# Fused S4D, attention and sign-weight feed-forward on eight cores: a fourth score bank, a table of banks, wo's low halves on VectorE

## The chip, the cores and the metric

The kernel runs as one program on the 8 cores of one Trainium2 chip. Each core takes two of the sixteen sequences and shares nothing with the others. The metric is the device time of the slowest core in microseconds (us), as the median of the runs. Engines in the text: TensorE (PE, matmuls), VectorE (DVE), ScalarE (ACT), GpSimd (POOL) and SyncE (SP), which here only issues DMAs.

## What is computed

```python
h = tok_ref(log_dt, x, B, inv_A_real, A_imag, 1024)   # S4D kernel: 128 tokens x 1024 per sequence
h = concatenate([h, txt], axis=1)                      # 128 + 32 = 160 rows of 1024
h = h + attn(layernorm(h), Wq, Wk, Wv, Wo)             # 32 query heads, 8 key/value heads of 32, rotary, causal
h = h + ffn(layernorm(h), weight, bias, gate_w, in_channel_scale, out_channel_scale)
# ffn: routing = softmax(x @ gate_w.T); (x * (routing @ in_scale)) @ sign(weight).T * (routing @ out_scale) + bias
```

All inputs are float32. The products with Wq, Wk, Wv and Wo are made from 16-bit parts: a weight is scaled by a power of two and split into a high half (float16) and a low half (the rest), the activations likewise, and three matmuls (high x high, high x low, low x high) give one product.

## The kernel before, in words

A core holds activations as 128 channels x 8 blocks x 320 columns (two sequences of 128 tokens and 32 texts). Every engine has its instructions written out in one fixed order; the engines meet at semaphores only. The stages are: the S4D kernel and the tokens (to about 75 us); the first layer norm and the products for queries, keys and values (`qk_product(j)`, 48 matmuls each, j = 4 for the keys, and `v_product(t)`, 24 each); attention; the output projections (`projection(b, m)`, sequence b, block m of 128 output channels, 24 matmuls each, line 703); the second layer norm, the gate and the feed-forward.

Queries and keys are rotated (VectorE `rope`, GpSimd `rotate` and `rope_lo`, ScalarE `rope_hi`) and stacked into `qs` and `ks` by six DMAs per group, on SyncE's queue (`stack(n, j)`), with the four loads of wo between them (`load_o(n)`, 1 MB each, into the tile `raw`). Attention takes its maximum from a first pass: `maxima_scores(kv)` (TensorE, line 573) writes three parts M{kv}0, M{kv}1 and M{kv}t into score banks, VectorE's `maxima(kv)` (line 1420) reduces them, TensorE transposes the maxima of two key heads (`maxima_by_head(j)`), VectorE splits them (`maxima_split(j)`) and SyncE puts them into `qs` as two further rows (`maxima_rows(j)`). The second pass, `scores(n)` (line 608), writes four parts S{n}0 to S{n}3 for each of six groups; ScalarE's `probabilities(n)` (line 974) exponentiates them into `pf`; TensorE's `values(n)` (line 634) makes O{n} and the row sums R{n}; ScalarE's `inverses(n)`, VectorE's `normalised(n)` (line 1437), ScalarE's `attention_hi(n)` and GpSimd's or VectorE's `attention_lo(n)` leave the two halves in `x2`.

PSUM has eight banks of 128 x 512 float32. Banks 4 to 6 (`sa`) hold the score parts in turn, in the order of the list SCORES; banks 0 to 3 (`pj`) hold all other products in turn, the name at place n of USES in bank n modulo 4; bank 7 (`ms`) holds the gram of wo and small totals.

The weights of wo: `gram(3, ...)` (line 448, 64 matmuls) gives the sum of squares, `square_sums`, `total` and `scales` (line 1290) the power of two. Then ScalarE scales `raw` in place and casts it into the high half, a quarter at a time (`high_o(n)`, line 966), and GpSimd takes the difference as the low half (`low_o(n)`, line 1148). The projections wait for all of it (line 772); the first two of them are issued in halves (blocks 0 to 3 of the sum, then 4 to 7), because the attention groups 0 to 2 are complete before groups 3 to 5. The load of wf, which overwrites `raw`, waits for the low halves (line 353); ScalarE takes its sign (line 1025). Behind it in SyncE's queue are the loads of the expert scales (line 358), which VectorE squares and sums (lines 1565 and 1566) between the residuals of sequence 0.

The order of the work around the change is that of the lists of calls: TensorE lines 661 to 700 and 772 to 816, ScalarE 995 to 1022, GpSimd 1157 to 1165, VectorE 1462 to 1500.

Of the kernel before, what the change touches and what calls it, by code (L numbers as in the profile page):

```python
# [47 lines left out]
USES = ("mean0 mean1 var0 var1 qk4a qk4b qk0a qk0b qk1a qk1b qk2a qk2b qk3a qk3b v01 maxT0 v23 maxT1 maxT2 "  # L48
        "O0 R0 O1 R1 maxT3 O2 O3 R3 O4 O5 R5 "
        "o00 o01 o02 o03 o04 o05 o06 o07 o10 o11 o12 o13 o14 o15 o16 o17 "  # L50
        "f00 f01 f02 f03 f04 f05 f06 f07 f10 f11 f12 f13 f14 f15 f16 f17").split()
# [12 lines left out]
def fusion_kernel(nc, D, out_d):  # L64
    with ExitStack() as ctx, ExitStack() as early, ExitStack() as late:
# [3 lines left out]
        def sem(name):  # L69
# [101 lines left out]
        sa = [psum[:, 4 + b, :] for b in range(3)]  # L171
        late_banks = sa
# [8 lines left out]
        grams = {0: psum[:, 5, 0:128], 1: psum[:, 5, 128:256], 2: psum[:, 6, 0:128], 3: ms[:, 0:128]}  # L181
# [15 lines left out]
        hi_kv, lo_k, lo_v, hi_q, lo_q, scaled_o, hi_o, lo_o, sign_done = (  # L197
            sem(n) for n in ("hi_kv", "lo_k", "lo_v", "hi_q", "lo_q", "scaled_o", "hi_o", "lo_o", "sign_done"))
# [5 lines left out]
        sa_full, sa_free = ([sem(f"sa_{n}{b}") for b in range(3)] for n in ("full", "free"))  # L204
# [42 lines left out]
        def place(name):  # L247

            if name in LATE:
                at = LATE.index(name)  # L250
                return late_banks[at % 3], lt_full[at % 3], lt_free[at % 3], at // 3
            at = USES.index(name)
            return pj[at % BANKS], pj_full[at % BANKS], pj_free[at % BANKS], at // BANKS
# [15 lines left out]
        def score_full(eng, name):  # L269

            at = SCORES.index(name)
            eng.wait_ge(sa_full[at % 3], at // 3 + 1)
            return sa[at % 3]

        def score_read(eng, name):

            at = SCORES.index(name)
            eng.wait_ge(sa_free[at % 3], at // 3 + 1)

        def score_free(name):  # L280
            return sa_free[SCORES.index(name) % 3]

        def last_scores(r):
            return len(SCORES[r::3])
# [14 lines left out]
        def _(sp):  # L299
# [53 lines left out]
            sp.wait_ge(lo_o, KB // 2)  # L353
# [12 lines left out]
        def _(pe):  # L366
# [81 lines left out]
            def gram(n, w, first, blocks):  # L448
# [6 lines left out]
                last.then_inc(gram_full, 1)  # L455

            def total(n, col, cols):
                pe.wait_ge(diag_ready, n)
                mm(ms[:, 384 + col:384 + col + cols], avg[:, :], sq[:, col:col + cols], start=True, stop=True).then_inc(tot_full, 1)
# [107 lines left out]
            def score_bank(name):  # L567
                at = SCORES.index(name)
                if at >= 3:
                    pe.wait_ge(sa_free[at % 3], at // 3)  # L570
                return sa[at % 3], sa_full[at % 3]
# [128 lines left out]
            values(5)  # L700


            def projection(b, m, halves=(0, 1)):
                ps, f = bank(f"o{b}{m}") if 0 in halves else place(f"o{b}{m}")[0:2]
                c, x = slice(128 * m, 128 * m + 128), x2[:, :, :, CB[b]]
                for h in halves:
                    if m == 0:

                        pe.wait_ge(at_lo, (3, 5)[h] if b == 0 else (3, 6)[h])
# [4 lines left out]
                if 1 in halves:  # L714
                    last.then_inc(f, 1)
# [986 lines left out]
```

## Time and profile before

| | us |
|---|---|
| median of 3 runs | 273.48 (272.50 to 278.36) |
| the profiled execution: its own time | 271.05 |
| its span (slowest core, core 4) | 269.3 |
| spans of the eight cores | 266.4 to 269.3 |
| TensorE busy, share of the span | 198.9 (74%) |
| VectorE | 176.2 (65%) |
| ScalarE | 122.2 (45%) |
| GpSimd | 98.8 (37%) |

The profile is of one execution, on its slowest core. Busy time is a sum over the span; matmuls overlap in the pipeline, so a busy TensorE is not one at its peak. Attention lies between about 127 and 202 us of the span, the projections between 202 and 234. In the chain that ended last TensorE has 40%, VectorE 27%, ScalarE 14% and issue 9% of the span. The mean granted TensorE clock of core 4 is 0.866 of full speed.

### The profile page before, as it was taken

How to read it: one execution, taken by the hardware profiler on the slowest of the kernel's cores; microseconds unless marked ns; L12 is line 12 of the kernel's file. 1: busy time of each engine (PE TensorE's matmuls, PEld its weight loads, DVE VectorE, ACT ScalarE, POOL GpSimd, SP SyncE). 2: the span in 40 equal slices, each digit the busy share in tenths (PEclk: the TensorE clock that was granted, in tenths of full speed). 3: DMA queues.
4: the chain of work that ended last, by engine and by line, in shares of the span. 5: the costliest groups of instructions: out<-in, count | busy, mean ns of one | idle time of the engine just before them, and what ended most of it. 6: DMA issues, size and time to landing. Idle time of an engine off the chain costs nothing.

```text
span 269.3 us, 5471 instructions; the slowest of 8 cores (266.4 to 269.3 us)
## 1 busy us (share of the span) xinstructions
PE 198.9 (74%) x2310; PEld 141.5 (53%) x2310; DVE 176.2 (65%) x298; ACT 122.2 (45%) x153; POOL 98.8 (37%) x98
## 2 busy tenths in 40 slices
PE   0288848286635089993999966969698999698795
PEld 0122645175522057772678932333437998686695
DVE  4874999757769996831356432455436877787984
ACT  1288726445952690121010089496875851052310
POOL 0588566447320004874131025356422530230100
PEclk9995795757975579998699998688799999999999
DMA  6999400000000000059992000000791000000022
GB/s 174 308 303 302 150 1 2 0 2 2 4 2 0 0 2 0 13 123 234 287 261 76 5 2 0 2 2 1 268 353 37 2 0 2 2 1 24 27 78 73
DMA packets 13375, 21.05 MB, mean 78 GB/s; under 512 B 3595, under 2 KB 12430, under 8 KB 12558
## 3 DMA queue, kind: packets, MB, share of 16 engines
q1 hardware_dynamic: 13350, 20.70, 27.1%
q8 instruction: 18, 0.29, 0.4%
q14 instruction: 7, 0.06, 0.1%
HBM read 16.88 MB, written 1.31 MB: 68 GB/s over the span
## 4 chain that ended last, share of the span: by engine, by line
PE 40%; DVE 27%; ACT 14%; issue 9%; POOL 6%; DMA 3%; SPq 1%; DVEq 0%; POOLq 0%; ACTq 0%
DVE prod L1353 2%; PE psum L711 2%; PE psum L713 2%; PE psum L712 2%; ACT raw L970 2%; POOL att L1141 2%; ACT rawkv L979 2%; PE psum L426 2%; PE psum L533 2%; PE psum L767 2%; PE psum L768 2%; PE psum L534 2%; PE psum L535 2%; DMA qs<-rt 2%; PE psum L641 2%
## 5 line engine op out<-in xcount | busy, mean ns | idle before, releaser
L533 PE MATMUL psum<-x,wqk 128*128 128x320 f16 x80 | 25.2, 315 | 7.5 <-DVE x L1385 7.5
L711 PE MATMUL psum<-x,wo 128*128 128x160 f16 x128 | 26.8, 233 | 1.3 <-DVEq L1454 1.3
L1151 POOL TENSOR_TENSOR wo<-raw,wo 128x2048 f16<-128x2048 f32 x4 | 16.3, 4077 | 29.3 <-ACT wo L972 29.3
L713 PE MATMUL psum<-x,wo 128*128 128x160 f16 x128 | 26.8, 233 | 0.0
L712 PE MATMUL psum<-x,wo 128*128 128x160 f16 x128 | 26.8, 233 | 0.0
L534 PE MATMUL psum<-x,wqk 128*128 128x320 f16 x80 | 25.3, 316 | 0.0
L535 PE MATMUL psum<-x,wqk 128*128 128x320 f16 x80 | 25.1, 314 | 0.0
L1141 POOL TENSOR_TENSOR att<-prod 128x320 f32<-128x320 f32 x5 | 8.4, 1679 | 33.9 <-DVE prod L1412 33.9
L958 ACT ACTIVATE rt<-att 128x640 f16<-128x640 f32 x5 | 3.7, 737 | 36.3 <-POOL att L1142 30.0
L1423 DVE TENSOR_REDUCE mxa<-psum 128x4 f32<-128x512 f32 x16 | 10.4, 686 | 12.6 <-PE psum L586 12.4
L767 PE MATMUL psum<-x,wqk 128*128 128x160 f16 x128 | 18.4, 233 | 0.0
L768 PE MATMUL psum<-x,wqk 128*128 128x160 f16 x128 | 18.4, 233 | 0.0
L1118 POOL TENSOR_TENSOR wo<-lw,wo 128x1024 f32<-128x1024 f32 x5 | 13.9, 2776 | 7.7 <-ACT lw L856 7.7
L979 ACT ACTIVATE rawkv<-psum,fac 128x512 f32<-128x512 f32 x24 | 14.6, 685 | 0.2 <-ACT vv L962 0.2
L533 PEld LDWEIGHTS psum<-x,wqk 128*128 128x128 f16 x80 | 8.3, 103 | 11.4 <-issue 7.8
L711 PEld LDWEIGHTS psum<-x,wo 128*128 128x128 f16 x128 | 12.6, 98 | 2.5 <-DVEq L1454 1.4
L444 PE MATMUL psum<-ident,xf 128*64 128x64 f32 x128 | 6.2, 250 | 9.6 <-ACT h L869 4.9
L767 PEld LDWEIGHTS psum<-x,wqk 128*128 128x128 f16 x128 | 12.5, 98 | 0.6 <-issue 0.5
L621 PE MATMUL psum<-bmask 128*128 128x512 bf16 x16 | 6.6, 412 | 8.2 <-ACT rawkv L979 7.3
L970 ACT ACTIVATE raw<-raw,scale 128x2048 f32<-128x2048 f32 x4 | 8.0, 2004 | 10.1 <-DVE dq L1297 10.1
L712 PEld LDWEIGHTS psum<-x,wo 128*128 128x128 f16 x128 | 12.5, 98 | 0.1
L768 PEld LDWEIGHTS psum<-x,wqk 128*128 128x128 f16 x128 | 12.5, 98 | 0.0
(259 smaller groups left out, 602.5 us busy)
## 6 DMA issues: line engine op xcount, KB each, us to landing
raw<-in_wq SPq DMA_DIRECT2D x1, 4096.0 KB, 18.4
raw<-in_wo SPq DMA_DIRECT2D x4, 1024.0 KB, 8.9
raw<-in_wf SPq DMA_DIRECT2D x1, 4096.0 KB, 16.2
qs<-rt SPq DMA_DIRECT2D x24, 80.0 KB, 6.3
out<-h SPq DMA_DIRECT2D x8, 160.0 KB, 1.9
rawkv<-in_wk SPq DMA_DIRECT2D x1, 1024.0 KB, 8.1
rawkv<-in_wv SPq DMA_DIRECT2D x1, 1024.0 KB, 10.6
grid<-in_grid SPq DMA_DIRECT2D x1, 840.0 KB
```

What stands on the lines that cost most here:

```text
L533: mm(out, w_hi(k), x[:, 0, k, :], start=(k == 0), stop=False)
L534: mm(out, w_hi(k), x[:, 1, k, :], start=False, stop=False)
L535: last = mm(out, w_lo(k), x[:, 0, k, :], start=False, stop=(k == KB - 1))
L711: mm(ps[:, 0:TB], wo[:, 0, k, c], x[:, 0, k, :], start=(k == 0), stop=False)
L712: mm(ps[:, 0:TB], wo[:, 0, k, c], x[:, 1, k, :], start=False, stop=False)
L713: last = mm(ps[:, 0:TB], wo[:, 1, k, c], x[:, 0, k, :], start=False, stop=(k == KB - 1))
L767: mm(ps[:, 0:TB], wf[:, k, c], x2[:, 0, k, CB[b]], start=(k == 0), stop=False)
L768: last = mm(ps[:, 0:TB], wf[:, k, c], x2[:, 1, k, CB[b]], start=False, stop=(k == KB - 1))
L979: A(pf[:, 4 * (n % 2) + g, :], ps, ACT.Exp, scale=fac[:, 0:1]).then_inc(score_free(f"S{n}{g}"), 1)
L1118: gp.tensor_tensor(amp, lw[q % 4], amp, ALU.mult).then_inc(low_ready, 1)
L1141: gp.tensor_tensor(rot[:, n % 2, 0], prod[:, 0], prod[:, 1], ALU.subtract)
L1151: gp.tensor_tensor(wo[:, 1, k], raw[:, k, :], wo[:, 0, k], ALU.subtract).then_inc(lo_o, 1)
```

## The change

It has five parts.

1. Bank 7 becomes the fourth score bank; the score parts go around four banks instead of three. The gram of wo and its total go to bank 0 instead, under the name `gram3`. The later total of the experts' squares stays in bank 7 and waits for the last score.
2. USES becomes a table: each of the banks 0 to 3 has its own list of names.
3. ScalarE scales and casts wo in one pass (`high_o`); three of the four quarters stand ahead of `v_copy(2)` and the first probabilities, the fourth between the first and second. The low halves move from GpSimd (4 operations of 128x2048) to VectorE (8 operations of 128x1024, with the scale applied in the same operation), spread between its other work. The load of wf waits for the eighth of them.
4. TensorE's order: the last query product and `v_product(0)` move ahead, the gram of wo stands ahead of `maxima_scores(3)`, the total directly behind it; on VectorE the sum of squares and the scales move ahead of `maxima(3)`.
5. The blocks 0, 1 and 2 of sequence 0's projection share one bank, `first`: their first halves and then their second halves are issued behind `values(5)`, and VectorE reads all three in one operation.

```diff
-USES = ("mean0 mean1 var0 var1 qk4a qk4b qk0a qk0b qk1a qk1b qk2a qk2b qk3a qk3b v01 maxT0 v23 maxT1 maxT2 "
-        "O0 R0 O1 R1 maxT3 O2 O3 R3 O4 O5 R5 "
...
+REST = [f"o0{m}" for m in range(3, 8)] + [f"o1{m}" for m in range(8)] + [f"f{b}{m}" for b in range(2) for m in range(8)]
+USES = [early.split() + REST[at::4] for early, at in (
+    ("mean0 qk4a qk1a qk3a gram3 O0 O2 first", 1), ("mean1 qk4b qk1b qk3b v23 R0 maxT3 O4", 0),
+    ("var0 qk0a qk2a v01 maxT1 O1 O3 O5", 2), ("var1 qk0b qk2b maxT0 maxT2 R1 R3 R5", 3))]
...
-        sa = [psum[:, 4 + b, :] for b in range(3)]
-        late_banks = sa
+        sa = [psum[:, 4 + b, :] for b in range(BANKS)]
+        late_banks = sa[0:3]
...
-            sp.wait_ge(lo_o, KB // 2)
+            sp.wait_ge(lo_o, KB)
             sp.dma_start(raw[:, :, :], D["wf"]).then_inc(ld_f, 16)
...
             qk_product(4)
-            for j in range(3):
+            for j in range(4):
                 qk_product(j)
             maxima_scores(0)
-            qk_product(3)
+            v_product(0)
             maxima_scores(1)
-            v_product(0)
-            maxima_scores(2)
             v_product(1)
             maxima_by_head(0)
+            maxima_scores(2)
+            pe.wait_ge(ld_o, 64)
+            gram(3, raw[:, :, :], 0, 8, bank("gram3")[1])
             maxima_scores(3)
-            pe.wait_ge(ld_o, 64)
-            gram(3, raw[:, :, :], 0, 8)
+            total(3, 3, 1, pj[0])
             v_product(2)
             maxima_by_head(1)
-            total(3, 3, 1)
             v_product(3)
             maxima_scores(4)
...
+            def first_projections(half):
+
+                ps, f = place("first")[0:2] if half else bank("first")
+                pe.wait_ge(at_lo, (3, 5)[half])
+                pe.wait_ge(lo_o, (4, 8)[half])
+                for m in range(3):
+                    c, x, o = slice(128 * m, 128 * m + 128), x2[:, :, :, CB[0]], ps[:, TB * m:TB * m + TB]
+                    for k in range(KB)[HALVES[half]]:
+                        mm(o, wo[:, 0, k, c], x[:, 0, k, :], start=(m == k == 0), stop=False, skip_group_check=True)
+                        mm(o, wo[:, 0, k, c], x[:, 1, k, :], start=False, stop=False, skip_group_check=True)
+                        last = mm(o, wo[:, 1, k, c], x[:, 0, k, :], start=False, stop=(m == 2 and k == KB - 1), skip_group_check=True)
+                if half:
+                    last.then_inc(f, 1)
...
-            pe.wait_ge(lo_o, KB // 2)
-            projection(0, 0, [0])
-            projection(0, 1, [0])
-            projection(0, 0, [1])
-            projection(0, 1, [1])
-            for m in range(2, KB):
+            values(5)
+            first_projections(0)
+            first_projections(1)
+            for m in range(3, KB):
                 projection(0, m)
             pe.wait_ge(diag_ready, 4)
+            pe.wait_ge(sa_free[3], last_scores(3))
...
-                A(raw[:, k, :], raw[:, k, :], ACT.Copy, scale=scale[:, 3:4]).then_inc(scaled_o, 1)
-                act.wait_ge(scaled_o, n + 1)
-                A(wo[:, 0, k], raw[:, k, :], ACT.Copy).then_inc(hi_o, 1)
+                A(wo[:, 0, k], raw[:, k, :], ACT.Copy, scale=scale[:, 3:4]).then_inc(hi_o, 1)
...
             high_o(0)
+            high_o(1)
+            high_o(2)
             v_copy(2)
             act.wait_ge(fac_ready, 1)
             probabilities(0)
-            high_o(1)
+            high_o(3)
             probabilities(1)
             inverses(0)
-            high_o(2)
             probabilities(2)
-            high_o(3)
...
-            for n in range(KB // 2):
-                low_o(n)
             for n in range(4):
                 attention_lo(n)
...
+            def low_o(k):
+                dve.wait_ge(hi_o, k // 2 + 1)
+                v.scalar_tensor_tensor(wo[:, 1, k], raw[:, k, :], scale[:, 3:4], wo[:, 0, k], ALU.mult, ALU.subtract).then_inc(lo_o, 1)
...
             maxima_split(0)
+            square_sums(slice(3, 4), 3)
+            scales(2, slice(3, 4), WBITS, pj[0])
+            dve.wait_ge(scale_ready, 2)
+            v.sem_inc(free("gram3"), 1)
+            v.tensor_scalar(fac[:, 1:2], dq[:, 1:2], dq[:, 3:4], -1.0, ALU.mult, ALU.mult).then_inc(fac_ready, 1)
             maxima(3)
             queries_of_texts(3)
-            square_sums(slice(3, 4), 3)
             maxima_split(1)
-            scales(2, slice(3, 4), WBITS)
...
+            low_o(0)
             maxima(4)
+            low_o(1)
+            low_o(2)
             maxima(5)
             maxima_split(2)
+            low_o(3)
             maxima(6)
+            low_o(4)
             dve.wait_ge(rope_ready, QKB)
             normalised(0)
             maxima(7)
             maxima_split(3)
+            low_o(5)
             normalised(1)
+            low_o(6)
             normalised(2)
+            low_o(7)
             normalised(3)
             normalised(4)
             attention_lo(4)
...
-            residual(0, 0)
-            residual(0, 1)
-            residual(0, 2)
+            ps = full(dve, "first")
+            v.scalar_tensor_tensor(h2[:, 0:3, CB[0]], blocks_of(ps, THIRDS[0]), fac[:, 1:2], h2[:, 0:3, CB[0]], ALU.mult, ALU.add).then_inc(free("first"), 1)
             residual(0, 3)
```

## Rows read from the trace of the kernel before

**Rows 1.** Stretches of core 4: busy us (instructions) by engine, clock, DMA share, GB/s.
```profile
165.00:175.00 10.00, 7.61 (x44) 2.78 (x45) 3.02 (x7) 6.20 (x8) 4.07 (x1) 0.66 0.01 1
175.00:185.00 10.00, 7.42 (x70) 3.29 (x73) 4.36 (x9) 9.90 (x11) 5.10 (x2) 0.83 0.01 2
```

**Rows 2.** The chain that ended last, stretch 140 to 210: start, us, what.
```profile
155.65 2.01 ACT raw L970
...
160.25 2.42 ACT rawkv L979 x4
162.68 1.90 ACT raw L970
...
173.93 1.90 ACT raw L970
```

**Rows 3.** Waits of 120 to 210 us: in total, times, longest.
```profile
ACT raw L970 <- DVE dq L1297: 10.1, 1, 10.1
```

**Rows 4.** TensorE in order of time: start, us, operation, idle before it.
```profile
127.31 0.58 PE L584 MATMUL psum<-bmask 128*128 128x512 bf16 x1 [4.39 <-DMA qs<-rt]
...
146.24 3.83 PE L454 MATMUL psum<-raw 128*128 128x128 bf16 x64
...
167.14 0.61 PE L621 MATMUL psum<-bmask 128*128 128x512 bf16 x1 [2.52 <-ACT rawkv L979]
...
168.96 1.94 PE L641 MATMUL psum<-rawkv,vv 128*32 128x512 f32 x8
...
194.02 1.06 PE L641 MATMUL psum<-rawkv,vv 128*32 128x512 f32 x8
...
202.03 0.24 PE L711 MATMUL psum<-x,wo 128*128 128x160 f16 x1
...
206.87 0.24 PE L711 MATMUL psum<-x,wo 128*128 128x160 f16 x1 [1.25 <-DVEq L1454]
...
216.84 0.32 PE L780 MATMUL psum<-sq,avg 128*128 128x2 f32 x2
```

**Rows 5.** ScalarE in order of time.
```profile
159.50 0.58 ACT L962 ACTIVATE vv<-psum 128x512 f32<-128x512 f32 x1
...
172.67 0.60 ACT L987 ACTIVATE att<-psum 128x512 f32<-128x512 f32 x1 [3.77 <-PE psum L645]
...
197.17 2.41 ACT L979 ACTIVATE rawkv<-psum,fac 128x512 f32<-128x512 f32 x4
...
207.33 7.01 ACT L1025 ACTIVATE wqk<-raw 128x8192 f16<-128x8192 f32 x1
```

**Rows 6.** VectorE by line and shape: busy, mean ns.
```profile
L1423 DVE TENSOR_REDUCE mxa<-psum 128x4 f32<-128x512 f32 x16 | 10.4, 686 | 12.6 <-PE psum L586 12.4
L1302 DVE SCALAR_TENSOR_TENSOR wqk<-raw,scale,wqk 128x2048 f16<-128x2048 f32 x4 | 9.8, 2495 | 0.0
...
L1256 DVE SCALAR_TENSOR_TENSOR prod<-prod,psum 128x1024 f32<-128x1024 f32 x1 | 1.2, 1220 | 0.0
```

**Rows 7.** VectorE in order of time.
```profile
32.64 3.04 DVE L1319 TENSOR_TENSOR wo<-lw,wo 128x1024 f32<-128x1024 f32 x1 [0.22 <-DVE lw L1256]
...
175.15 0.68 DVE L1445 TENSOR_TENSOR att<-psum,att 128x512 f32<-128x512 f32 x1
...
210.70 2.27 DVE L1565 TENSOR_TENSOR att<-qs 8x2048 f32<-8x2048 f32 x1
```

**Rows 8.** The page's groups: the low halves on GpSimd.
```profile
L1151 POOL TENSOR_TENSOR wo<-raw,wo 128x2048 f16<-128x2048 f32 x4 | 16.3, 4077 | 29.3 <-ACT wo L972 29.3
```

**Rows 9.** Short stretches: the DMA share falls when wo has landed.
```profile
140.00:141.00 1.00, 1.00 (x11) 0.90 (x10) 0.40 (x2) 0.74 (x1) 0.17 (x1) 1.00 0.91 377
141.00:142.00 1.00, 1.00 (x15) 0.75 (x14) 0.34 (x1) 0.00 (x0) 0.98 (x1) 1.00 0.13 41
```

**Rows 10.** SyncE's queue: the load of wf.
```profile
188.22 0.41 SPq L354 DMA_DIRECT2D raw<-in_wf  x1
```

**Rows 11.** The page's DMA issues: KB each, us from issue to landing.
```profile
raw<-in_wf SPq DMA_DIRECT2D x1, 4096.0 KB, 16.2
```

More of the change, by code:

```diff
@@ L203, in fusion_kernel @@
         lt_full, lt_free = ([sem(f"late_{n}{b}") for b in range(3)] for n in ("full", "free"))
-        sa_full, sa_free = ([sem(f"sa_{n}{b}") for b in range(3)] for n in ("full", "free"))
+        sa_full, sa_free = ([sem(f"sa_{n}{b}") for b in range(BANKS)] for n in ("full", "free"))
         stacked, token_rows, text_rows = [sem(f"stacked{n}") for n in range(QKB)], [sem(f"token_rows{j}") for j in range(4)], [sem(f"text_rows{j}") for j in range(4)]
@@ L251, in place @@
                 return late_banks[at % 3], lt_full[at % 3], lt_free[at % 3], at // 3
-            at = USES.index(name)
-            return pj[at % BANKS], pj_full[at % BANKS], pj_free[at % BANKS], at // BANKS
+            if name in ("o00", "o01", "o02"):
+                name = "first"
+            b = [name in uses for uses in USES].index(True)
+            return pj[b], pj_full[b], pj_free[b], USES[b].index(name)
         def full(eng, name):
@@ L446, in turned, with gram @@
                 last.then_inc(by_channel, 1)
-            def gram(n, w, first, blocks):
+            def gram(n, w, first, blocks, f=gram_full):
                 hi = w.bitcast(BF16).rearrange("p k (n two) -> p k n two", two=2)[:, :, :, 1]
@@ L454, in gram, with total @@
                     last = mm(grams[n], block_, block_, start=(i == 0), stop=(i == len(todo) - 1))
-                last.then_inc(gram_full, 1)
-            def total(n, col, cols):
+                last.then_inc(f, 1)
+            def total(n, col, cols, area=ms):
                 pe.wait_ge(diag_ready, n)
-                mm(ms[:, 384 + col:384 + col + cols], avg[:, :], sq[:, col:col + cols], start=True, stop=True).then_inc(tot_full, 1)
+                mm(area[:, 384 + col:384 + col + cols], avg[:, :], sq[:, col:col + cols], start=True, stop=True).then_inc(tot_full, 1)
             pe.wait_ge(stat_ready, 1)
@@ L568, in score_bank @@
                 at = SCORES.index(name)
[L569 to L571 removed]
+                if at >= BANKS:
+                    pe.wait_ge(sa_free[at % BANKS], at // BANKS)
+                return sa[at % BANKS], sa_full[at % BANKS]
             def maxima_scores(kv):
@@ L699, in _, with projection @@
             values(4)
-            values(5)
-            def projection(b, m, halves=(0, 1)):
-                ps, f = bank(f"o{b}{m}") if 0 in halves else place(f"o{b}{m}")[0:2]
+            def first_projections(half):
[9 more added lines that the diff above has]
+                if half:
+                    last.then_inc(f, 1)
+            def projection(b, m):
+                ps, f = bank(f"o{b}{m}")
                 c, x = slice(128 * m, 128 * m + 128), x2[:, :, :, CB[b]]
-                for h in halves:
-                    if m == 0:
-                        pe.wait_ge(at_lo, (3, 5)[h] if b == 0 else (3, 6)[h])
+                for h in range(2):
+                    if b == 1 and m == h == 0:
+                        pe.wait_ge(at_lo, 6)
                     for k in range(KB)[HALVES[h]]:
@@ L713, in projection @@
                         last = mm(ps[:, 0:TB], wo[:, 1, k, c], x[:, 0, k, :], start=False, stop=(k == KB - 1))
-                if 1 in halves:
-                    last.then_inc(f, 1)
+                last.then_inc(f, 1)
             def mean(b):
@@ L1146, in rope_lo @@
                 gp.tensor_tensor(rt[:, n % 2, :, 1, :], rot[:, n % 2], rt[:, n % 2, :, 0, :], ALU.subtract).then_inc(rope_ready, 1)
-            def low_o(n):
-                k = slice(2 * n, 2 * n + 2)
-                pool.wait_ge(hi_o, n + 1)
-                gp.tensor_tensor(wo[:, 1, k], raw[:, k, :], wo[:, 0, k], ALU.subtract).then_inc(lo_o, 1)
             def attention_lo(n):
@@ L1161, in _ @@
             rope_lo(4)
-            for n in range(KB // 2):
-                low_o(n)
             for n in range(4):
                 attention_lo(n)
-            for r in range(3):
+            for r in range(BANKS):
                 pool.wait_ge(sa_full[r], last_scores(r))
@@ L1280, in square_sums @@
             def square_sums(cols, n):
-                dve.wait_ge(gram_full, cols.stop)
+                if cols.start == 3:
+                    full(dve, "gram3")
+                else:
+                    dve.wait_ge(gram_full, cols.stop)
                 count = cols.stop - cols.start
```

24 lines of the change are left out of this document (10 added, 14 removed).

## The prediction, made before the changed kernel ran

> **What bounds the kernel now.** I read the time slices first, then the chain that ended last, then each engine's order of time around the change. Up to about 127 us and from 208 us on the change touches next to nothing; between them lies attention, and there no engine is full. In two of its stretches TensorE is busy 7.6 and 7.4 us of 10, at granted clocks of 0.66 and 0.83 [rows 1]. What sets the pace is a ring of engines that wait for each other in a fixed order, and the chain shows ScalarE in it again and again: its pass over `raw` for wo starts at 155.65, stands ahead of the second and the third probabilities at 162.68 and 173.93, and takes 1.9 to 2.0 us each time [rows 2]. Before the first of them ScalarE sits idle for 10.1 us, for wo's scale [rows 3]. TensorE stands still 4.39 us ahead of M0's scores, for the stacked queries, and 2.52 us for a score bank that ScalarE has to read; both times it then runs at the lower of its two clocks (1.2 GHz, against 2.4), as an eightfold value product of 1.94 us against 1.06 shows [rows 4].
>
> **The front: queries first.** The last query product (48 matmuls) now stands ahead of M0's scores. It needs nothing late, so it fills the 4.39 us and keeps the clock up; M0 follows at about 129.3 instead of 127.31, and all that came behind the product comes earlier. By the durations of the same steps before, TensorE is through M2's scores near 138, where before it had passed M3 at 146.24 [rows 4]. The next step is the gram of wo, and it needs the load: the DMA share falls from 0.91 to 0.13 at 141 us [rows 9], and SyncE's issues of the load do not move. So the gram starts at 141.2 instead of 146.24, a gain of **5.0**. TensorE has then waited 3 us. Between a drop (after 2.52 us) and none I take a drop: the 3.83 us gram [rows 4] costs 3.8 at the full clock, 7.7 at the lower throughout; I take 5.9, **2.1** more than before, for the lower clock has not lasted longer than 5 or 6 us after the stalls of 2.52 and 4.39.
>
> **Scale of wo.** Before, the gram ended at 150.07 and ScalarE began at 155.65, with two value products, the transposes of the maxima and the split of them in between: 5.6 us. Now the sum of squares (about 0.6) runs beside M3's scores (1.1), then the total and the four small scale operations (0.9): 2.1 us. Gain **3.5**. ScalarE starts on wo at 155.65 - 5.0 + 2.1 - 3.5 = **149.2**.
>
> **ScalarE's half of wo.** Four passes of 1.9 to 2.0 us fall away, 7.8 us in all, since the scale now rides on the cast. But three casts, not one pair, stand ahead of the first probabilities: 3 x 1.95 and the copy of the values, 0.6 [rows 5], so these start at 149.2 + 6.5 = 155.7 instead of 160.25 [rows 2]. Gain there 4.5.
>
> **VectorE's half.** GpSimd loses 4 x 4.08 = 16.3 us [rows 8], on no path by itself, as it idled. VectorE gains eight operations of 128x1024. The same form with 128x2048 took 2.50 us, so 1.25 by half; one 128x1024 of that operation took 1.22 [rows 6]. I take 1.2, 9.6 us in all. The upper bound is the 3.04 us of a two-input operation of that size while GpSimd worked [rows 7]; the lower is nothing, where it falls into idle time. All eight stand in VectorE's queue ahead of something that TensorE waits for, so I step through it. A `maxima` is 2 x 0.69 [rows 6] and a short one, 1.7 together; a split 1.6; a `normalised` 2.2, three of the kind that starts at 175.15 [rows 7].
>
> **Stepping through the ring.** Four score banks let three M parts or four S parts be written while the previous one is read. M4 ends at 155.2, S0 at 156.9, its probabilities at 158.1. low_o(1), low_o(2) and maxima(5) end at 160.5, so the last banks of S1 are written then, and its probabilities end near 162.5. With values(0) at the lower clock, inverses(0) starts near 165.5, where before it was 172.67 [rows 5]: 7 ahead. From there VectorE carries the chain: maxima(6), low_o(4), normalised(0) to 170; maxima(7) 171.7; split 173.8; low_o(5) and normalised(1) 177.2; low_o(6) and normalised(2) 179.7; low_o(7) 181. ScalarE's probabilities(3) run from 177.9, (4) from 180.7, (5) from 184.3, where before the last began at 197.17 [rows 5]: 13 ahead. They gained because before, ScalarE alone had 3.9 us of wo ahead of probabilities(1) and (2) each, and again ahead of attention_hi(0).
>
> **The first projections.** values(5) now stands ahead of them, as before in effect: it ends near 188.7, and the first half projection starts there, not at 202.03 [rows 4]. 36 matmuls instead of 24 run before the second half's `at_lo`, ready by about 190.4; the first half ends at 191.2, so nothing waits. Before, the third projection stood 1.25 us for the bank of O4 [rows 4]; the common bank was freed long ago, so this goes: **1.25** more. The last matmul that stood at 216.84 [rows 4] would come about 14.6 earlier. One read of 480 columns takes the place of three reads of 160, some 0.5 us off VectorE, hidden.
>
> **What is late next.** The load of wf waits for the eighth low half, near 181, where before it was issued at 188.22 [rows 10]: only 7 earlier, while the projections come 14 earlier. SyncE then issues the experts' loads behind it. It landed 16.2 us after its issue [rows 11], so now near 197.2; VectorE asks for the experts near 195.4 (before: 210.70 [rows 7]) and waits 1.8 us, then squares and sums them for 4.5, to 201.7. TensorE has four banks of projections to fill until 202.1, so that just fits. The sign pass of 7.01 us [rows 5] then runs 197 to 204, some 10 us ahead of its use. The four score banks take bank 7; the later `ms` total waits for the last scores, long read. Everything behind shifts as one. **Sum:** 13.3 + 1.25 = 14.6, less 1.1 for some thirty semaphore hops that my steps round away: 13.5. The profiled execution took 271.05 (span 269.3), 2.4 under the median of the three; it would go to 257.5, and the median from 273.48 to **260.0**.
>
> **A rule weighed.** A two-input VectorE operation took 3.04 us beside GpSimd and 1.22 alone [rows 6, 7]. The Trainium skill, "SBUF — State Buffer", section "Who interferes with whom", says that a VectorE instruction with two inputs in SBUF contends with a GpSimd instruction that reads SBUF. By that rule, the trace agrees; it speaks against putting the low halves on VectorE, and gives the first rival.
>
> **Rivals.** (1) *VectorE's queue is dearer than stepped.* GpSimd still has four low halves of attention; if each meets a low half of wo, and four of the eight cost 3.04, that is 4 x 1.8 = 7.3 us on VectorE's chain: 267.3; with half of it 263.6. For it: from 166 on VectorE is the chain. Against it: GpSimd is idle most of that time. 263.5 to 268: chance 0.21. (2) *The gain comes to rest on the wf load.* If low_o(7) is late or the transfer takes 22 to 26 us instead of 16.2 [rows 11], the experts land at 203 to 207, VectorE stalls in front of residual(0,4), and 6 to 10 of the 13.5 go: 266 to 271. Chance 0.12, most of it above 268. (3) *TensorE's clock*, the one that ends slower. The stage keeps stalls, at other places. If the lower clock held through all of it, the two stretches would need 7.61 x 0.66/0.5 = 10.0 and 7.42 x 0.83/0.5 = 12.3 us of TensorE alone [rows 1], 22.3 for 20; over the 58 us from 144 to 202 that is 6.5 us more than before: 280. It decides once the mean clock there is below about 0.6. Against it: stalls get shorter, the busy share rises. Chance 0.05. (4) *The table of banks or the wider queue order costs what it gains*, so that attention is as long as before: 272 to 275, 0.03. That the change does not do what it says is excluded for the casts; four passes are gone from the text.
>
> **How the numbers follow.** Forecast 0.59: 255.5 to 263.5, the low end without the two clock drops (2.1 and 1.9 less). All cases: faster 0.80 = 0.59 + 0.19 + a little of (2); same 0.14; slower 0.06. Two per cent (5.5 us, to 268.0) is what this measurement can tell from no change. The range for 8 in 10 goes from 255.5 to 268.5.
>
> **What would show it.** Right: the first wo cast near 149, ScalarE's wo lines four of 1.9 us; the gram at 141 with a stall ahead of it; low halves at 1.2 us; probabilities(5) near 184; first projection near 189 with no stall behind it; wf issued near 181; the end of the projections 13 to 15 us earlier and the rest unchanged in length. Wrong: low halves of 2 us and more; VectorE idle between its maxima, TensorE waiting for ScalarE as before; a stall for the experts' load; lower clock through the attention.

## The result, and the profile after

The changed kernel takes **265.06 us** (median of 4 runs, 264.13 to 265.75) against 273.21 us for the kernel before; the ratio is 0.9732, 95% interval 0.9686 to 0.9778. It is faster by 8.2 us where 13.5 us were forecast. The profiled execution took 264.92 us, its span is 262.8 us on core 1. (Executions in which the cores of one die ran at a lower clock are left out of all comparisons.)

The spans of the two profiled executions differ by less than the medians: 269.3 - 262.8 = 6.5 us. The execution profiled before, at 271.05 us, lay 2.2 us under the median of 273.21; the one profiled now is at its median.

The page of the changed kernel, the engines' totals and the granted clock:

```profile
PE 197.7 (75%) x2310; PEld 143.9 (55%) x2310; DVE 186.1 (71%) x304; ACT 115.0 (44%) x149; POOL 81.2 (31%) x94
...
PEclk9999997759765558999997799998899979999999
```

ScalarE lost 7.2 us, GpSimd 17.6, VectorE gained 9.9: the edit did what it says. Now the steps, in TensorE's order of time (start, us, operation, idle before it):

```profile
130.25 0.38 PE L586 MATMUL psum<-bmask 128*128 128x512 bf16 x1
...
145.02 5.25 PE L456 MATMUL psum<-raw 128*128 128x128 bf16 x64 [5.70 <-DMA raw<-in_wo]
```

M0 follows the last query product with no wait and at the full clock (0.38 us, against 0.58 in [rows 4]). But then TensorE stands still for 5.70 us for the load of wo, and the gram starts at 145.02, hardly earlier than before (146.24). ScalarE and VectorE in order of time:

```profile
152.30 5.79 ACT L980 ACTIVATE wo<-raw,scale 128x2048 f16<-128x2048 f32 x3 [13.85 <-DVE dq L1301]
...
159.20 2.43 ACT L987 ACTIVATE rawkv<-psum,fac 128x512 f32<-128x512 f32 x4 [0.63 <-PE psum L624]
...
188.21 2.41 ACT L987 ACTIVATE rawkv<-psum,fac 128x512 f32<-128x512 f32 x4
```

```profile
156.79 1.28 DVE L1468 SCALAR_TENSOR_TENSOR wo<-raw,scale,wo 128x1024 f16<-128x1024 f32 x1 [0.16 <-DVE mt L1437]
...
182.39 0.93 DVE L1455 SCALAR_TENSOR_TENSOR att<-att 128x256 f32<-128x256 f32 x1
...
203.96 2.28 DVE L1581 TENSOR_TENSOR att<-qs 8x2048 f32<-8x2048 f32 x1 [4.11 <-DMA qs<-in_we]
```

The first probabilities start at 159.20, one microsecond earlier than in [rows 2]; the last end at 190.62, nine earlier than in [rows 5] (197.17 + 2.41). So the gain arises *between* them. A low half takes 1.28 us, eight times. Behind attention VectorE waits 4.11 us for the experts' loads, which [rows 7] do not show. In two stretches of attention VectorE is now the nearly full engine, with 9.23 and 8.88 us of 10 (the columns are TensorE, its weight loads, VectorE, ScalarE, GpSimd, then the clock), and TensorE's clock is up from 0.66 and 0.83 [rows 1]:

```profile
165.00:175.00 10.00, 7.71 (x84) 3.89 (x77) 9.23 (x15) 6.43 (x11) 1.16 (x1) 1.00 0.02 3
175.00:185.00 10.00, 7.34 (x84) 4.10 (x86) 8.88 (x13) 4.93 (x10) 2.41 (x2) 0.86 0.01 3
```

The chain that ended last (start, us, what) now passes through both loads:

```profile
134.28 10.70 DMA raw<-in_wo
...
195.13 8.81 DMA qs<-in_we
203.96 2.29 DVE att L1581
```

The second wait does not end with VectorE. TensorE runs out of work behind it, and when it goes on with the experts' total, its granted clock falls to 0.50 until about 213 us:

```profile
208.60 0.38 PE L790 MATMUL psum<-sq,avg 128*128 128x2 f32 x2 [2.20 <-DVE sq L1582]
...
210.00:211.00 1.00, 1.00 (x10) 1.00 (x9) 0.58 (x4) 0.56 (x1) 0.64 (x2) 0.50 0.00 0
```

From this total to the centring of sequence 0's second norm (line 1363) it takes 4.35 us (208.60 to 212.95); before, at the full clock, it took 2.70 (216.84 [rows 4] to 219.54).

One core misleads here, so the comparisons below rest on the mean over the eight cores of one profiled execution: when the gram starts and how long TensorE idled ahead of it, when ScalarE starts on wo, when the first probabilities start and the last end, when the squares of the experts start, and the span. "Stretch" is last end less first start, from the numbers before rounding. The times are medians, that of the kernel before over all three chips used; ratios to the kernel before, with their intervals, stand in the text. "Changed, again", "hold stack", "load early" and "wf in quarters" ran on one chip, "old wo split", "three banks" and "values first" on a second, the last four rows on a third; the kernel before took 272.65, 272.24 (a single execution) and 272.32 us on them. The two rows of the changed kernel differ by 0.5 us up to the last probabilities, by 1.1 and 1.3 in the next two columns and not at all in the stretch; differences of that size say little.

| kernel | gram (idle) | wo on ScalarE | first prob. | last prob. | stretch | experts | span | time |
|---|---|---|---|---|---|---|---|---|
| before | 145.3 (0) | 154.7 | 159.3 | 198.1 | 38.8 | 209.2 | 267.8 | 272.4 |
| changed | 143.8 (5.0) | 151.4 | 158.3 | 189.9 | 31.6 | 202.1 | 260.2 | 265.1 |
| changed, again | 143.3 (5.1) | 150.9 | 157.8 | 189.4 | 31.6 | 201.0 | 258.9 | 264.9 |
| hold stack | 141.2 (2.8) | 148.5 | 155.4 | 187.3 | 31.8 | 198.6 | 256.7 | 262.6 |
| load early | 139.5 (1.4) | 147.3 | 154.8 | 186.6 | 31.8 | 197.8 | 256.1 | 261.8 |
| wf in quarters | 142.8 (4.6) | 150.6 | 157.5 | 189.3 | 31.8 | 198.4 | 257.3 | 261.2 |
| old wo split | 143.4 (4.9) | 151.2 | 158.1 | 193.3 | 35.2 | 202.5 | 261.4 | 264.8 |
| three banks | 143.1 (5.1) | 150.8 | 158.1 | 191.5 | 33.4 | 202.3 | 260.7 | 265.0 |
| values first | 143.8 (0.2) | 149.7 | 156.1 | 189.0 | 32.9 | 201.2 | 259.5 | 263.8 |
| quarters, old split | 143.0 (4.7) | 150.7 | 157.6 | 192.8 | 35.1 | 201.9 | 260.9 | 264.5 |
| quarters, three banks | 143.0 (4.9) | 150.7 | 158.0 | 191.3 | 33.2 | 200.9 | 259.6 | 264.0 |
| quarters, both old | 143.2 (5.2) | 151.0 | 158.3 | 197.1 | 38.8 | 206.7 | 265.4 | 270.4 |
| combined | 140.6 (0.2) | 147.5 | 156.0 | 188.0 | 32.0 | 197.1 | 256.1 | 261.5 |

### The profile page after: what moved, and what is told of

Same layout as the page of the kernel before. It is cut to its first block, busy times and chain, and to the rows that moved or that the text cites. A ratio compares the mean times of both kernels' runs of the same rounds, so it can differ in the third digit from the quotient of the medians.

```text
span 262.8 us, 5475 instructions; the slowest of 8 cores (257.0 to 262.8 us)
## 1 busy us (share of the span) xinstructions
PE 197.7 (75%) x2310; PEld 143.9 (55%) x2310; DVE 186.1 (71%) x304; ACT 115.0 (44%) x149; POOL 81.2 (31%) x94
## 4 chain that ended last, share of the span: by engine, by line
PE 34%; DVE 33%; issue 12%; DMA 8%; ACT 5%; POOL 5%; SPq 2%; DVEq 0%; POOLq 0%
DMA raw<-in_wo 4%; PE psum L535 4%; PE psum L536 4%; PE psum L537 4%; DMA qs<-in_we 3%; PE psum L428 3%; DVE prod L1357 2%; PE psum L408 2%; PE psum L779 2%; PE psum L778 2%; PE psum L456 2%; DVE g L1272 2%; DVE wo L1468 2%; DVE mxa L1427 2%; DVE gt L1273 2%
## 5 line engine op out<-in xcount | busy, mean ns | idle before, releaser
L723 PE MATMUL psum<-x,wo 128*128 128x160 f16 x104 | 22.6, 239 | 0.2 <-DVE h L1576 0.2
L724 PE MATMUL psum<-x,wo 128*128 128x160 f16 x104 | 22.5, 239 | 0.0
L725 PE MATMUL psum<-x,wo 128*128 128x160 f16 x104 | 22.5, 238 | 0.0
L1158 POOL TENSOR_TENSOR x<-att,x 128x512 f16<-128x512 f32 (+1 forms) x4 | 5.5, 1368 | 48.8 <-ACT x L1001 48.8
L980 ACT ACTIVATE wo<-raw,scale 128x2048 f16<-128x2048 f32 x4 | 7.8, 1998 | 13.9 <-DVE dq L1301 13.9
L456 PE MATMUL psum<-raw 128*128 128x128 bf16 x128 | 9.1, 238 | 5.7 <-DMA raw<-in_wo 5.7
L428 PE MATMUL psum<-wo,g 128*32 128x64 f32 x256 | 11.3, 272 | 1.9 <-issue 1.9
L428 PE MATMUL psum<-wo,gt 128*32 128x64 f32 x256 | 11.3, 271 | 1.4 <-issue 1.4
L456 PEld LDWEIGHTS psum<-raw 128*128 128x128 bf16 x128 | 8.8, 107 | 6.1 <-DMA raw<-in_wo 5.8
## 6 DMA issues: line engine op xcount, KB each, us to landing
raw<-in_wq SPq DMA_DIRECT2D x1, 4096.0 KB, 18.3
raw<-in_wf SPq DMA_DIRECT2D x1, 4096.0 KB, 16.8
```

The source lines that it names most:

```text
L428: last = mm(by_steps[q % 2][r:r + 32, h // 4, :], part[:, gr % 2, LH * (q % 2) + h, :, :].rearrange("p i c -> p (i c)"), ampL[:, LH * q + ...
L456: last = mm(grams[n], block_, block_, start=(i == 0), stop=(i == len(todo) - 1))
L723: mm(ps[:, 0:TB], wo[:, 0, k, c], x[:, 0, k, :], start=(k == 0), stop=False)
L724: mm(ps[:, 0:TB], wo[:, 0, k, c], x[:, 1, k, :], start=False, stop=False)
L725: last = mm(ps[:, 0:TB], wo[:, 1, k, c], x[:, 0, k, :], start=False, stop=(k == KB - 1))
```

## Experiments 1: the late load of wo

**The changed kernel again**, on the chip of "hold stack", "load early" and "wf in quarters".

> The changed kernel itself once more, as the yardstick on this chip for the other three. Both theories: 8 us (3%) under the kernel before, 264 to 266 us. By the profile after, the gram of wo starts 4 to 6 us after TensorE is ready for it, and VectorE waits 3 to 4 us for the experts' loads.

Measured: 264.9 us (264.4 to 267.0), ratio to before 0.9733 (0.9669 to 0.9796).

**Hold the last stacking.**

```diff
             load_o(3)
+            sp.wait_ge(ld_o, 64)
             stack(4, 3)
```

> SyncE waits for the whole of wo before it issues the last six stacking DMAs. Theory A: these DMAs, which the change brought forward from 142 us to 137 us, now share the queues with the last quarter of wo and hold it up; then the gram of wo starts at 140.5 to 141.5 us instead of 142.5 to 145 us, and the time falls by 2 to 3 us, or by less where the projections wait for the experts anyway. Rival B: the load of wo ends when it does because of what was ahead of it in the queues and of the other cores at the memory; then the gram starts at 142.5 to 145 us as before and the time stays within 0.5 us, or grows by up to 1 us, since the last queries come later.

Measured: 262.6 us, ratio 0.963 (0.9579 to 0.9681), 2.3 us under the changed kernel; its longest execution (263.95) is shorter than the shortest of the changed kernel again (264.4). The gram starts 2.1 us earlier, as theory A has it: from the issue of wo's fourth quarter to the gram it is now 9.0 us on the mean core, against 10.9. With that the mean core has the forecast's start (141.2) and its wait (2.8 us, forecast 3). The slowest core of that run is later:

```profile
142.49 5.09 PE L457 MATMUL psum<-raw 128*128 128x128 bf16 x64 [2.81 <-DMA raw<-in_wo]
```

Here the load ends at about 142.4 with no stacking behind it. So the collision explains the lateness of the mean core, and not the differences between the cores.

**The fourth quarter of wo earlier.**

```diff
             load_o(2)
-            stack(3, 2)
             load_o(3)
+            stack(3, 2)
             stack(4, 3)
```

> The fourth quarter of wo is issued directly behind the third, ahead of the stacking of queries 2, so at 128 us instead of 133 us. Theory A and B both: the bytes of wo that stand behind slow small packets are fewer; the gram starts 2 to 4 us earlier, at 139 to 142 us. If the start of the gram sets the pace of all that follows, the end comes 2 to 3 us earlier; if instead the stacked queries 2, now 2 to 3 us later, or the experts' loads at the end set it, the time stays within 0.5 us.

Measured: 261.8 us, ratio 0.9601 (0.9565 to 0.9636), 3.1 us under the changed kernel; the gram starts 3.9 us earlier, and ScalarE's first cast, the first and the last probabilities come 3.6, 3.0 and 2.7 us earlier. The start of the gram sets the pace of all behind it.

**The value products into the wait.**

```diff
             maxima_scores(2)
+            v_product(2)
+            v_product(3)
             pe.wait_ge(ld_o, 64)
             gram(3, raw[:, :, :], 0, 8, bank("gram3")[1])
             maxima_scores(3)
             total(3, 3, 1, pj[0])
-            v_product(2)
             maxima_by_head(1)
-            v_product(3)
```

> The last two value products (2 x 2.6 us) stand ahead of the gram of wo, in the place where TensorE waits for the load. Theory: the late load is what holds the changed kernel back, in two ways: the gram is late, and the value products that could fill the wait stand behind it. Then the wait of 4.4 to 6 us goes to under 1, the gram starts at the same time, M4 and the first scores come 4 to 5 us earlier, the first probabilities are held by ScalarE's three casts instead of by the scores and start 0 to 1 us earlier than now, and the time falls by 0.5 to 2 us. Rival: the first scores set the pace of all that follows; then it falls by 4 to 5 us.

Measured: 263.8 us, about 1 us under the changed kernel, and little more than its executions differ among themselves (263.8 to 265.1 against 264.4 to 267.0). The wait is gone (0.2 us), the gram starts when it did, and the first probabilities start 1.7 us earlier, but the last end only 0.4 us earlier: the stretch grew by 1.3. So 5.2 us of work out of TensorE's way bought 1, and the early gram 3. With no wait ahead of it the gram runs at the full clock, so ScalarE's first cast comes 5.9 us behind its start instead of 7.6. In these three experiments the time follows this cast: it comes 2.4, 3.6 and 1.2 us earlier, and the time is 2.3, 3.1 and 1.1 us shorter. What counts is when ScalarE gets the scale, not when TensorE is free.

**M0 ahead of the last query product**, as before the change.

```diff
-            for j in range(4):
+            for j in range(3):
                 qk_product(j)
             maxima_scores(0)
+            qk_product(3)
             v_product(0)
```

> The changed kernel with the scores M0 ahead of the last query product, as before the change. Theory: the product's 6.5 us ahead of M0 filled TensorE's 4.4 us of idle time, but TensorE then waits for wo's load some 5 us later; so the order gives nothing as long as that load is late: M0 is at 128 us again, TensorE idles there and runs at its lower clock, the gram starts at the same 142.5 to 145 us with hardly a wait ahead of it, and the time stays within 1 us of the changed kernel's 265. The last stacking DMAs come later than in the changed kernel, behind VectorE's rotation, so by the collision that the held-stack run showed the gram could even start 1 to 2 us earlier. Rival: the order is worth what was forecast for it, and taking it back costs 3 to 5 us.

Only one execution counts, with 263.8 us, so the time is told with reserve. On the mean of cores 2 to 7 of the trace (granted clocks of 0.874 to 0.9) the gram starts at 144.5, with no wait at all, and the last probabilities end at 189.5. So far as this shows, the new order of the front gave nothing: what it saved ahead of M0 was waited for again ahead of the gram. The earlier gram that the expectation held possible did not show.

## Experiments 2: the experts' loads

**wf in four quarters**, each behind its own low halves.

```diff
-            for j in range(4):
-                maxima_rows(j)
-            sp.wait_ge(lo_o, KB)
-            sp.dma_start(raw[:, :, :], D["wf"]).then_inc(ld_f, 16)
+            def load_f(n):
+                k = slice(2 * n, 2 * n + 2)
+                sp.wait_ge(lo_o, 2 * n + 2)
+                sp.dma_start(raw[:, k, :], D["wf"][:, k, :]).then_inc(ld_f, 16)
+            maxima_rows(0)
+            maxima_rows(1)
+            load_f(0)
+            maxima_rows(2)
+            load_f(1)
+            maxima_rows(3)
+            load_f(2)
+            load_f(3)
...
-            act.wait_ge(ld_f, 16)
+            act.wait_ge(ld_f, 64)
```

> wf is loaded in four quarters, each as soon as the low halves of that quarter of wo are made, instead of whole behind the eighth. Theory C: behind the changed attention the projections wait for the experts' loads, which stand behind wf in the queue; then VectorE's wait for them (4.1 us) disappears, the squares of the experts start at 198.5 to 200 us instead of 201 to 204 us, and the time falls by 2 to 3 us. Rival D: that wait is covered by the four banks of projections that TensorE still fills; then the time stays within 0.5 us.

Measured: 261.2 us, ratio 0.9576 (0.9541 to 0.9611), 3.7 us under the changed kernel, with attention as it was (stretch 31.8). SyncE's queue and VectorE's first use of the experts, on the slowest core of that run:

```profile
161.28 0.33 SPq L355 DMA_DIRECT2D raw<-in_wf  x1
```

```profile
200.39 2.52 DVE L1589 TENSOR_TENSOR att<-qs 8x2048 f32<-8x2048 f32 x1
```

The first quarter is on its way at 161 instead of 185 us, and no idle time is named ahead of the experts' squares: Theory C, and a little more than the 2 to 3 us expected. More, because TensorE's clock now stays up where it fell behind the wait in the changed kernel. The total has no wait ahead of it, and the centring follows 2.69 us later, at 209.55:

```profile
206.86 0.32 PE L798 MATMUL psum<-sq,avg 128*128 128x2 f32 x2
```

From the last probabilities to the centring it is 18.3 us on every core here, and 22.3 on the slowest core of the changed kernel: the wait and the clock cost 4.0 us there. On the mean core they cost 1.4 us in one execution of the changed kernel and 2.0 in the other, as VectorE's wait is as short as 1.0 us on some cores; the time goes by the slowest. The experts' own loads are issued at 194.93 here and at 194.32 in the changed kernel, so it is not their issue that became earlier. They no longer travel beside wf: here the DMA share is 0 from 190 to 192 us, there it is 0.46 or more from 188 to 201.

## Experiments 3: what of the change brought the gain

**wo's old split** (ScalarE scales in place and casts, GpSimd makes the low halves, all in their old places):

```diff
-                A(wo[:, 0, k], raw[:, k, :], ACT.Copy, scale=scale[:, 3:4]).then_inc(hi_o, 1)
+                A(raw[:, k, :], raw[:, k, :], ACT.Copy, scale=scale[:, 3:4]).then_inc(scaled_o, 1)
+                act.wait_ge(scaled_o, n + 1)
+                A(wo[:, 0, k], raw[:, k, :], ACT.Copy).then_inc(hi_o, 1)
...
+                gp.tensor_tensor(wo[:, 1, k], raw[:, k, :], wo[:, 0, k], ALU.subtract).then_inc(lo_o, 1)
```

> The changed kernel with wo split as before: ScalarE scales a quarter in place and casts it, GpSimd makes four low halves of 128x2048, in the old places of the order. Theory: the split is the larger part of the gain between the first and the last probabilities (38.2 us before, 31.6 us after): the three pairs of passes between the probabilities come back, 3 x 3.9 less the single 1.95 us, partly beside other waits, so the stretch grows by 5 to 7 us and the time by 4 to 7 us, to 269 to 272 us. Rival: the fourth score bank and the order alone already gave the stretch its length; then the time grows by under 2 us.

**Three score banks** (the turn over `sa` has length 3; the final total has no wait):

```diff
-        sa = [psum[:, 4 + b, :] for b in range(BANKS)]
+        SB = 3
+        sa = [psum[:, 4 + b, :] for b in range(SB)]
```

> The changed kernel with three score banks in turn instead of four; bank 7 is left to the small total at the end. Theory: TensorE again waits for ScalarE or VectorE to read a bank at each of the fourteen score groups; four or five of the waits of 0.5 to 2 us lie on the chain, so the time grows by 2 to 4 us over the changed kernel (265), to 267 to 269 us. Rival: with VectorE's queue as the chain of the stage a bank more is worth nothing, and the time stays within 0.7 us.

Measured: 264.8 and 265.0 us. By the time alone, both parts of the change would be worth nothing, as the two rivals have it and against both theories. The table says otherwise: the stretch grew by 3.6 (5 to 7 were expected) and 1.8 us, the last probabilities end 3.9 and 2.1 us later, yet the experts' squares start only 1.5 and 1.3 us later, for these wait for a transfer. Theory and measurement part at the end of attention. With the old split wf is issued at 182.4 us on the mean core, 1.5 us *earlier* than in the changed kernel, since it waits for GpSimd's last low half and not for VectorE's, and no core waits for the experts any more. The wait, and the fall of the clock behind it, hid what attention had lost on the slowest core; the mean span does show a part, 261.4 and 260.7 against 258.9 us. That was put to the test by taking the wait away first.

**Quarters with the old split.** Both diffs together, and quarter n of wf waits for GpSimd's low half n:

```diff
-                sp.wait_ge(lo_o, 2 * n + 2)
+                sp.wait_ge(lo_o, n + 1)
```

> The quartered load of wf (261.2 us) with wo's old split on ScalarE and GpSimd. Theory: taking the old split back cost nothing in the changed kernel (265.1 against 264.9 us) only because the projections then waited for the experts' loads anyway; attention itself was 4 us longer (last probabilities at 193.3 against 189.4 us, mean of the cores). Here, with that wait gone, the 4 us must show: 264.5 to 266 us. Rival: the old split is as good; then the time stays within 1 us of 261.2.

Measured: 264.5 us, ratio 0.9701 (0.9641 to 0.9762), 3.3 us over the quarters alone; stretch 35.1. (The quarters alone ran on another chip; by the ratios to the kernel before it is 3.4 us.)

**Quarters with three banks**, both diffs as above.

> The quartered load of wf (261.2 us) with three score banks. Theory: the fourth bank shortens attention by some 2 us (last probabilities at 191.5 us with three, 189.4 us with four), hidden in the changed kernel by the wait for the experts' loads; here it shows: 262.5 to 264 us. Rival: a bank more is worth nothing: within 0.7 us of 261.2.

Measured: 264.0 us, ratio 0.9693 (0.9641 to 0.9745), 2.8 us over (3.2 by the ratios); stretch 33.2.

**Quarters with both old**, all three diffs.

> The quartered load of wf with both the old split and three score banks: of the change, the order ahead of the probabilities and the common bank of the first projections are left. Theory: the split and the bank are worth 4 and 2 us, added up or less where both take away the same wait: 266 to 268 us. Rival: either alone is enough to keep the ring of engines going; then both together cost much more than the sum of the two, 270 us or over.

Measured: 270.4 us, ratio 0.9945 (0.9911 to 0.9979), **9.2 us** over the quarters alone (10 by the ratios), more than 3.3 + 2.8. The stretch is 38.8 us, that of the kernel before to a tenth. So the new split of wo and the fourth bank are the whole of the 7.2 us that attention lost, and each takes away part of what the other would have to: the bank is worth 3.7 us of the stretch with the old split and 1.5 with the new. The rival ("much more than the sum", 270 us or over) is what came. What within the new split counts, the cast in one pass, its place ahead of the probabilities or the low halves on VectorE, was not tried one by one. Who waits for whom between 155 and 200 us, on the slowest core with both old:

```profile
DVE mxa L1445 <- PE psum L598: 8.3, 5, 3.1
DVE mt L1454 <- PE psum L617: 7.5, 3, 4.9
...
PE psum L633 <- ACT rawkv L998: 5.6, 3, 2.5
```

and of the changed kernel, 155 to 195 us:

```profile
DVE mt L1436 <- PE psum L607: 2.5, 3, 1.2
PE psum L627 <- ACT rawkv L987: 1.9, 1, 1.9
```

With both old, TensorE waits for score banks that ScalarE has to read, and VectorE waits for TensorE's maxima. Over 155 to 197 us TensorE's waits for ScalarE's probabilities (lines of PE, all score parts) come to 8.2 us on the mean core with both old, 6.2 with the old split alone, 2.9 with three banks alone and 2.1 with neither. So the new split takes away most of them, since ScalarE is then not late, and the bank is worth more the later ScalarE is.

**All three helpful edits**: wf in quarters, the fourth quarter of wo early, one value product ahead of the gram. To the diffs of the quarters and of the early load comes:

```diff
             maxima_scores(2)
+            v_product(2)
             pe.wait_ge(ld_o, 64)
             gram(3, raw[:, :, :], 0, 8, bank("gram3")[1])
             maxima_scores(3)
             total(3, 3, 1, pj[0])
-            v_product(2)
             maxima_by_head(1)
```

> Three edits on the changed kernel: wf in quarters, the fourth quarter of wo issued directly behind the third, and the third value product ahead of the gram of wo. Theory: each removes one of the things that held the changed kernel back, the late load (3.1 us alone), the wait for the experts' loads (3.7 us alone) and what is left of TensorE's wait for wo. The gram starts at 140 to 142.5 us with under 1 us of wait, the first probabilities at 153.5 to 155 us, the experts' squares start at 194 to 196 us, and the time is 257 to 259 us. Rival: the first two overlap, since the early load was already partly hidden behind the experts' wait or the other way around; then it is 260 to 261 us.

Measured: 261.5 us, ratio 0.9596 (0.9536 to 0.9656): no better than the quarters alone at 261.2, against the theory and half a microsecond above the rival's range. The gram does start at 140.6 with hardly a wait (0.2 us), but then TensorE waits elsewhere. On the slowest core:

```profile
149.37 0.38 PE L469 MATMUL psum<-sq,avg 128*128 128x1 f32 x2 [1.87 <-DVE sq L1299]
152.56 0.58 PE L613 MATMUL psum<-ident,mxa 128*8 128x128 f32 x2 [2.81 <-DVE mxb L1437]
```

VectorE is behind there, and the first probabilities start 8.4 us after ScalarE's first cast (6.9 in the changed kernel). The trace names what VectorE waited for, the stacked queries 2, which now come behind all of wo:

```profile
145.13 0.29 DVE L1430 COPY qb<-qs 96x512 f16<-96x512 f16 x1 [8.30 <-DMA qs<-rt]
```

In the changed kernel this copy starts at 141.60. Here the maxima behind it keep VectorE busy until 148.6, so the sums of squares start at 148.71, though the gram is through at 146.43. The early load alone has such a wait too (7.58 us on core 1), but its gram ends at 148.15 there and the squares follow at 148.47. So the value product moved ahead lets the gram end 1.7 us sooner, and the squares come no sooner. A second part is the slowest core: the mean span is 256.1 us against 257.3 with the quarters alone, the largest 259.6 against 259.3. The best time is that of the quarters, 11 us under the kernel before.

## Why the prediction was right, and where its steps were off

The sign, the place of the gain and the range for 8 in 10 (255.5 to 268.5) were right; the size was off by 5.1 us. The main case's own range, 255.5 to 263.5, was missed: 265.06 lies in the band of rival 1, whose mechanism did not come. Nor is the miss really as small as 5.1. The prediction worked from one trace and added its gain to the median, as if the changed kernel's profiled execution would again lie 2.4 us under its median; it lay 0.1 under. On the spans of the slowest cores the gain is 6.5 us. Of the 14.6 that the prediction added up, the front took away 3.9, the wait for the experts' loads 2.4, and the clock behind it 1.65: some 6.6 are left.

- **The front.** M0 with no stall and the full clock: right. *Failed:* "SyncE's issues of the load do not move. So the gram starts at 141.2". It started at 145.02, 3.8 later. The load of wo and the stacking DMAs go through SyncE's one queue, and the step had moved six of these up from 142.44 (core 4 before) to 138.29 (core 1 after), into the transfer; the prediction left them out. Holding them back brought the mean core to 141.2, 2.1 us earlier. The rest is in the reading: [rows 9] are one core's, and the cores differ. On core 1 the fourth quarter was issued at 134.28, on core 4 before at 133.13, and on core 2 of the kernel before at 130.91, where it had ended by 138:

```profile
138.00:139.00 1.00, 1.00 (x12) 0.90 (x10) 0.87 (x3) 0.34 (x1) 0.63 (x1) 1.00 0.00 0
```

- **The clock drop** at the gram: 5.25 us measured, 5.9 taken. Right in kind; the granted clock was 0.50 from 145 to 148 us and 1.00 from 149 on.
- **Scale of wo and first probabilities.** From the gram's start to ScalarE's first cast 7.3 us (forecast 8.0), from there to the probabilities 6.9 (6.5). Right.
- **The ring.** From first to last probabilities 31.4 us on core 1, forecast 31.0, before 39.3. Right, and shown by undoing its two parts. What was not foreseen is that the parts overlap: the prediction gave the gain to ScalarE's passes and only let the bank allow it; the bank alone carries 1.5 us of the stretch, and 3.7 where the split is the old one.
- **Low halves** at 1.28 us against 1.2 taken. Rival 1, GpSimd in their way, fell: the only two-input operation of VectorE in attention that grew is the 0.93 us shown above (0.43 for the same at 192.69), beside a GpSimd operation that ran from 181.32 to 183.03. The Trainium skill, "SBUF — State Buffer", section "Who interferes with whom", says that a VectorE instruction with two inputs in SBUF contends with a GpSimd instruction that reads SBUF. That was seen there, and it cost VectorE 0.5 us, not 7. GpSimd's low halves of attention met those of wo only twice, at 181.32 and 184.30; both times VectorE's had begun first and took its 1.28 or 1.29 us, and the delay was GpSimd's (1.71 us at 181.32, 1.16 for the same shape at 173.57). The prediction had also compared unlike things: its 1.22 us operation reads one input from PSUM, its 3.04 us one reads both from SBUF. The 2.50 us for 128x2048 [rows 6], from which it took the 1.25, reads both from SBUF.
- **First projections.** They follow values(5) with no wait, at 192.61 (forecast 188.7, the front's 3.9 us later); the 1.25 us is gone, as forecast. From the last probabilities to the centring the kernel before took 20.0 us on the mean core, and the quarters 18.3; how much of this difference the common bank gave was not tried.
- **The experts' loads.** *Failed:* forecast as a wait of 1.8 us that "just fits" and costs nothing; it was 4.11 us, and behind it TensorE ran out of work for 2.20 us. wf was issued at 185.24 instead of 181, and landed 16.8 us later; the experts' loads, issued at 194.32, landed 1.9 us behind it. The total came at 208.60 against 216.84 [rows 4], 8.2 us earlier instead of 14.6. Then comes what the prediction left out: the clock fell to 0.50 behind this wait, and the way to the centring took 1.65 us more. The prediction knew such a fall from M0 and the gram, and here put it at nothing, since it took the wait to fit. This is rival 2 in its mechanism, at 4 us instead of 6 to 10.
- **The rest** was to stay as long as it was. From the centring of sequence 0's second norm to the end it did: 49.8 us on core 4 before (219.54 to 269.3) and 49.9 on core 1 after (212.95 to 262.8). Rival 3, the clock through attention, did not come: it rose there.

## What to carry to other kernels

When a step is moved up, ask for each DMA that it issues which transfer is then in flight, and read when that transfer starts and ends on every core, not on one. Price a new wait of TensorE with what its clock does behind it: here 2.2 us without work cost 1.65 more. An experiment that undoes a part can show no change only because a later wait covers it: take that wait away first, or compare the stage itself, before calling the part worthless. A big load that waits for the last of several readers can be cut at the readers; here that was worth 3.7 us.

## What the runs showed that was not expected

The same program's load of wo ends at times that differ by 2.5 us between cores of one execution (gram starts 142.5 to 145.0 in the changed kernel). Its fourth quarter is issued at 132.1 to 134.9 us, and from there to the gram it is 9.5 to 11.7 us. The sign pass behind wf's load starts between 199.1 and 203.2 us, between 195.6 and 198.7 with the quarters. The time is that of the slowest core, so the spread is part of it: the combined kernel has a mean span of 256.1 us and a largest of 259.6. And 31.6 + 3.6 + 1.8 is not 38.8: of two cures for one ring of waits, taking back one cost 3.3 or 2.8 us, and taking back both 9.2.
